# Layer 1 of a four-layer gated transformer: the low-rank pair merged into its weight, softmax products on GpSimd, values swapped by transfers

**Trace summary.** The page is one execution under the profiler, slowest core; times in us unless marked ns, Lnnn a source line. Parts: engine busy times, 40 slices in busy tenths (PEclk is TensorE's granted clock), DMA queues, the critical chain, the costliest instruction groups (busy, mean ns, idle before and its releaser), DMA issues.

```text
span 371.7 us, 4854 instructions; the slowest of 8 cores (366.9 to 371.7 us)
## 1 busy us (share of the span) xinstructions
PE 331.8 (89%) x1905; PEld 190.4 (51%) x1905; DVE 149.1 (40%) x297; ACT 132.3 (36%) x296; POOL 54.3 (15%) x65
## 2 busy tenths in 40 slices
PE   6799997976898778999899999988999898999996
PEld 2588864652354534534345445434875465444452
DVE  0468514556354191231777676203240037302110
ACT  2616434364333665203786514410123123221020
POOL 0616005065004000001543000000000000000000
PEclk9899997595799995999999999999999999999999
DMA  6999960008979590317666235433000594443800
GB/s 125 339 302 269 350 228 2 2 3 241 323 214 322 183 287 12 115 61 278 227 231 232 103 115 198 170 127 128 0 3 0 180 313 187 124 181 92 274 22 29
DMA packets 11703, 61.23 MB, mean 165 GB/s; under 512 B 1312, under 2 KB 2080, under 8 KB 6432
## 3 DMA queue, kind: packets, MB, share of 16 engines
q1 hardware_dynamic: 11680, 60.92, 50.3%
HBM read 60.65 MB, written 0.26 MB: 164 GB/s over the span
## 4 chain that ended last, share of the span: by engine, by line
PE 70%; DVE 14%; ACT 7%; issue 4%; DMA 2%; POOL 2%; SPq 0%; DVEq 0%; ACTq 0%
PE psum L331 45%; PE psum L413 7%; ACT area_a L947 6%; PE psum L352 4%; PE psum L671 2%; DMA area_b<-ctx_dram 2%; PE psum L429 2%; DVE area_a L1368 2%; PE psum L714 1%; DVE area_b L1379 1%; DVE area_a L1450 1%; POOL area_a L937 1%; DVE area_a L1448 1%; PE psum L494 1%; PE psum L402 1%
## 5 line engine op out<-in xcount | busy, mean ns | idle before, releaser
L947 ACT ACTIVATE area_a<-psum 128x128 f32<-128x128 f32 (+8 forms) x127 | 50.6, 422 | 148.0 <-PE psum L331 61.3
L331 PE MATMUL psum<-ring,area_a 128*128 128x512 f32 (+2 forms) x102 | 47.9, 614 | 3.3 <-ACT area_a L947 3.3
L331 PE MATMUL psum<-ring,xT 128*128 128x512 f32 (+2 forms) x100 | 41.1, 556 | 1.1 <-ACT xT L947 1.1
L879 POOL TENSOR_TENSOR ln_rstd<-ln_ve,minus_half 128x1 f32<-128x1 f32 (+1 forms) x11 | 7.0, 632 | 203.9 <-DVE ln_ve L1276 203.9
L413 PE MATMUL psum<-area_ar 128*128 128x512 f32 x96 | 32.2, 465 | 0.0
L331 PEld LDWEIGHTS psum<-ring,area_a 128*128 128x128 f32 (+1 forms) x102 | 19.1, 196 | 25.2 <-issue 24.5
L331 PE MATMUL psum<-area_ar 128*128 128x512 f32 x96 | 24.5, 414 | 4.9 <-DVE area_ar L1300 4.9
L331 PE MATMUL psum<-area_a,xT 128*128 128x512 f32 (+3 forms) x68 | 26.0, 524 | 2.8 <-ACT area_a L947 1.6
L331 PEld LDWEIGHTS psum<-ring,xT 128*128 128x128 f32 x100 | 18.3, 190 | 18.0 <-issue 12.6
L331 PE MATMUL psum<-ring,ctx_own 128*128 128x512 f32 (+2 forms) x56 | 26.3, 606 | 0.9 <-DVE area_b L1379 0.9
L352 PE MATMUL psum<-consts 128*128 128x512 f32 x58 | 26.7, 597 | 0.0
(11 more groups left out here) (162 smaller groups left out, 431.5 us busy)
## 6 DMA issues: line engine op xcount, KB each, us to landing
ring<-stream_dram SPq DMA_DIRECT2D x25, 1024.0 KB, 6.1
area_a<-stream_dram SPq DMA_DIRECT2D x10, 1024.0 KB, 6.5
area_b<-f_dram SPq DMA_DIRECT2D x6, 1024.0 KB, 14.7
ring<-stream_dram SPq DMA_DIRECT2D x5, 768.0 KB, 4.2
area_b<-ctx_dram SPq DMA_DIRECT2D x4, 512.0 KB, 9.8
area_a<-stream_dram SPq DMA_DIRECT2D x2, 768.0 KB, 4.1
area_b<-f_dram SPq DMA_DIRECT2D x2, 704.0 KB, 11.2
area_b<-l0w_dram SPq DMA_DIRECT2D x4, 256.0 KB, 9.1
```

The source lines that it names most:

```text
L331: mm = nc.tensor.matmul(dst, lhs, rhs, start=first and n == 0, stop=last and n == len(terms) - 1)
L879: nc.gpsimd.tensor_tensor(ln_rstd[:, at:at + n], ln_ve[:, at:at + n], minus_half[:, 0:n], ALU.pow).then_inc(rstd_ready, 1)
L947: return nc.scalar.activation(dst, src, function, **kw)
```

**Old kernel.**

| what | before |
|---|---|
| median of 3 runs | 372.9 us (372.87 to 384.71) |
| the profiled execution's own time | 373.46 us |
| its span, slowest core | 371.7 us |
| spans of the 8 cores | 366.9 to 371.7 us |
| TensorE matmul, busy | 331.8 us (89%) |
| VectorE, busy | 149.1 us (40%) |
| ScalarE, busy | 132.3 us (36%) |
| GpSimd, busy | 54.3 us (15%) |
| chain that ended last | TensorE 70%, VectorE 14%, ScalarE 7% |
| transfers | 61.23 MB, 165 GB/s in the mean |

**Computes.**

```python
# x: (16, 64, 512), ctx: (16, 64, 512)
...
# layer 1, attention: 32 query heads on 8 key/value heads of 16
q, k, v = ln(x) @ Wq, ctx @ Wk, ctx @ Wv
x = x + tanh(g_xattn[1]) * (softmax(q k^T / sqrt(16)) v) @ Wo
# layer 1, feed-forward: 512 -> 512, with 16 low-rank pairs of rank 16
def _L1_ffn_ref(x, W, bias, A, Bf, coeffs, scales):
    out = jnp.einsum('bsd,od->bso', x, W) + bias
    xa = jnp.einsum('bsd,erd->ebsr', x, A)
    w = coeffs * scales
    upd = jnp.einsum('ebsr,eor,e->bso', xa, Bf, w)
    return out + upd
x = x + tanh(g_ffn[1]) * _L1_ffn_ref(ln(x), ...)
# layer 2, attention: 32 query heads on 8 key/value heads of 128,
# queries and keys RMS-normalised; then a feed-forward with ternary weights
...
```

**Patch.**

`f1_turn` and `f1_merge` compute W + A^T diag(coeffs * scales) B on the chip: the two halves of A are turned on TensorE, ScalarE scales them, and each of four 128-row blocks of the merged weight is the sum of three products in one bank (two of the low-rank pair, and the identity times W). They stand between the layer-1 scores and the output product. The feed-forward is then one product with the merged weight; its bias, times the gate, is added to X ahead of it. The softmax multiply of groups 0 to 2 is done by GpSimd, that of group 3 by VectorE. The second half of the layer-2 values is computed behind the feed-forward, the keys of layer 2 are turned behind `turn_x(4)`, and the swapped values come by four transfers within SBUF, which stand in the queue ahead of the piece `l2q6`.

```diff
-LN_WARM = {1: 0, 2: 0, 3: 5, 4: 4, 5: 4, 6: 3, 7: 4}
+LN_WARM = {1: 0, 2: 0, 3: 0, 4: 0, 5: 4, 6: 3, 7: 4}
...
-    queue += pieces("l2v0", "l2v1") + f2("u2", "d2") + pieces("l1o", "f1ab", "f1w")
+    queue += pieces("l2v0", "f1ab") + f2("u2", "d2") + pieces("f1w", "l1o", "l2v1")
...
+    at = queue.index(("ring", "l2q6"))
+    queue[at:at] = [("swap", 0), ("swap", 1)]
...
@@ TensorE @@
+            def f1_turn(c):
+                w = weights("f1ab")
+                dst = gemm.fill(pe, ("f1at", c))
+                for kc in range(KC):
+                    mm = nc.tensor.transpose(dst[:, kc * P:(kc + 1) * P], w[:, kc * F1_ER + c * P:kc * F1_ER + (c + 1) * P], ident)
+                mm.then_inc(gemm.ready, 1)
+
+            def f1_merge(kc, parts=range(3)):
+                ab, w = weights("f1ab"), weights("f1w")
+                for c in range(2):
+                    gemm.copied(pe, ("f1at", c))
+                key = ("f1w", kc)
+                dst = quad.fill(pe, key) if parts[0] == 0 else quad.bank(key)
+                terms = [(f1["at"][:, c, kc * P:(kc + 1) * P], ab[:, KC * F1_ER + c * D:KC * F1_ER + (c + 1) * D]) for c in range(2)]
+                terms.append((ident, w[:, kc * D:(kc + 1) * D]))
+                mm = product(dst, [terms[i] for i in parts], parts[0] == 0, parts[-1] == 2)
+                if parts[-1] == 2:
+                    mm.then_inc(quad.ready, 1)
+
+            f1_turn(0)
             dst = [quad.fill(pe, ("l1s", g)) for g in range(4)]
...
-            l2_rows(gemm, "v", 1)
-            l2_swap(0)
-            l2_swap(1)
-            l2_turn_keys(0)
-            l2_turn_keys(1)
-            for g in range(4):
+            f1_turn(1)
+            def l1_turn(g):
                 dst = turn.fill(pe, ("l1t", g))
...
+            f1_merge(0)
+            l1_turn(0)
+            f1_merge(1)
+            l1_turn(1)
+            f1_merge(2, range(0, 1))
+            l1_turn(2)
+            l1_turn(3)
+            f1_merge(2, range(1, 2))
             dst = gemm.fill(pe, "l1o")
...
+            f1_merge(2, range(2, 3))
             w = weights("l1o")
...
+            f1_merge(3)
+            read_by("f1ab", quad)
+            read_by("f1w", quad)
             turn_x(3)
-            w = weights("f1ab")
-            dst = gemm.fill(pe, "f1a")
+            dst = gemm.fill(pe, "f1y")
             turned(3)
-            for c in range(2):
-                mm = product(dst[:, c * P:(c + 1) * P], [(w[:, kc * F1_ER + c * P:kc * F1_ER + (c + 1) * P], xT[:, kc, :]) for kc in range(KC)])
-            mm.then_inc(gemm.ready, 1)
-            ww = weights("f1w")
-            dst = gemm.fill(pe, "f1y")
-            product(dst, [(xT[:, kc, :], ww[:, kc * D:(kc + 1) * D]) for kc in range(KC)], last=False)
-            gemm.copied(pe, "f1a")
-            product(dst, [(l1["xa"][:, c, :], w[:, KC * F1_ER + c * D:KC * F1_ER + (c + 1) * D]) for c in range(2)], first=False).then_inc(gemm.ready, 1)
+            for kc in range(KC):
+                quad.copied(pe, ("f1w", kc))
+            product(dst, [(xT[:, kc, :], f1["w"][:, kc, :]) for kc in range(KC)]).then_inc(gemm.ready, 1)
+            l2_rows(gemm, "v", 1)
...
             turn_x(4)
+            l2_turn_keys(0)
+            l2_turn_keys(1)
             turned(4)
-            for half in range(2):
-                turn.copied(pe, ("l2kt", half))
-                gemm.copied(pe, ("l2vs", half))
             attention(2, l2, L2_HD, L2_KV, l2_p_ready, l2_o_read)
...
@@ transfers @@
+                elif kind == "swap":
+                    l2_v_ring(name).copied(sp, ("l2v", name))
+                    js = slice(4 * name, 4 * name + 4)
+                    for b in range(2):
+                        here, there = slice(b * S, (b + 1) * S), slice((1 - b) * S, (2 - b) * S)
+                        sp.dma_start(l2_vs[here, js, :], l2_v[there, js, :]).then_inc(l2_vs_in, 16)
...
@@ GpSimd @@
+            for g in range(3):
+                d, rs = l1["d"][:, g, :, :], l1["rs"][:, g, :]
+                pool.wait_ge(l1_rs_ready, g + 1)
+                nc.gpsimd.tensor_tensor(d, d, rs.unsqueeze(2).to_broadcast([P, 8, S]), ALU.mult).then_inc(l1_p_ready, 1)
...
@@ ScalarE @@
-            for g in range(4):
-                quad.copied(act, ("l1s", g))
-                ...
-                if g == 0:
-                    l2_rows(gemm, ("l2v", 1), l2_v, 1)
-                if g in (1, 2):
-                    l2_rows(gemm, ("l2vs", g - 1), l2_vs, g - 1)
...
-                    l2_turned_keys(g - 1)
...
+            def f1_turned(c):
+                if c == 0:
+                    act.wait_ge(er_ready, 1)
+                evacuate(gemm, ("f1at", c), f1["at"][:, c, :], gemm.filled(act, ("f1at", c)), scale=er_w[:, c:c + 1])
+            def f1_merged(kc):
+                evacuate(quad, ("f1w", kc), f1["w"][:, kc, :], quad.filled(act, ("f1w", kc)))
...
+            f1_turned(0)
+            f1_turned(1)
+            l1_exps(0)
+            l1_exps(1)
+            l1_exps(2)
+            l1_exps(3)
+            f1_merged(0)
+            l1_turned(0)
+            f1_merged(1)
+            l1_turned(1)
+            l1_turned(2)
+            l1_turned(3)
             evacuate(gemm, "l1o", l1["o"].rearrange("p r n -> p (r n)"), gemm.filled(act, "l1o"))
+            f1_merged(2)
             f2_abs("l1")
+            f1_merged(3)
             turned(3)
...
             turned(4)
+            act.wait_ge(qk_ready, 1)
+            l2_turned_keys(0)
+            l2_turned_keys(1)
+            l2_rows(gemm, ("l2v", 1), l2_v, 1)
...
@@ VectorE @@
-                softmax_back(l1["d"][:, g, :, :], l1["sm"][:, g, :], l1["rs"][:, g, :], 8, S, l1_p_ready)
+                if g < 3:
+                    link(V.tensor_reduce(out=l1["sm"][:, g, :], in_=l1["d"][:, g, :, :], axis=AX.X, op=ALU.add))
+                    V.reciprocal(l1["rs"][:, g, :], l1["sm"][:, g, :]).then_inc(l1_rs_ready, 1)
+                else:
+                    softmax_back(l1["d"][:, g, :, :], l1["sm"][:, g, :], l1["rs"][:, g, :], 8, S, l1_p_last)
...
+            V.tensor_scalar(l1["gb"], param("f1_bias"), tanh_g[:, 5:6], None, ALU.mult).then_inc(f1_gb_ready, 1)
             add_to_x(gemm, "l1y", tanh_g[:, 1:2])
             layer_norm(3)
-            src = gemm.filled(dve, "f1y")
-            V.tensor_tensor(l1["y"], src, param("f1_bias"), ALU.add).then_inc(gemm.out("f1y"), 1)
-            gemm.copied(dve, "f1y")
-            link(V.scalar_tensor_tensor(out=X[:, :], in0=l1["y"], scalar=tanh_g[:, 5:6], in1=X[:, :], op0=ALU.mult, op1=ALU.add))
+            dve.wait_ge(f1_gb_ready, 1)
+            dve.wait_ge(xn_ready, T + 6)
+            link(V.tensor_tensor(X[:, :], X[:, :], l1["gb"], ALU.add))
+            add_to_x(gemm, "f1y", tanh_g[:, 5:6])
             layer_norm(4)
```

More of the change, by code:

```diff
@@ L239, in build @@
         l1, a1 = carve(area_a, {"k": (2, P), "vt": (P,), "v": (OWN_B, 4, 2 * L1_HD), "q": (L1_REP, P), "d": (4, 2 * L1_REP, S),
-                                "pt": (4, L1_REP, P), "o": (L1_REP, P), "xa": (2, P), "y": (D,),
+                                "pt": (4, L1_REP, P), "o": (L1_REP, P), "gb": (D,),
                                 "mx": (4, 8), "sm": (4, 8), "rs": (4, 8)}, a0)
@@ L246, in build @@
         l0_v, l0_out = l0o["v"], l0o["out"]
+        f1, a1f = carve(area_a, {"at": (2, D)}, a1)
+        assert a1f <= 12 * TOK
+        m, _ = carve(area_a, {"w": (KC, D)}, 12 * TOK)
+        f1.update(m)
         l2, a5 = carve(area_a, {"q": (L2_KV, REP, P), "qs": (2, REP, L2_HD), "d": (2, REP, S), "pt": (2, 2, P), "o": (2, REP, P), "sq": (REP, L2_HD),
@@ L283, in build @@
         l2_k_meaned, l2_rk_ready, l2_ks_ready, qk_ready = (sem(n) for n in ("l2_k_meaned", "l2_rk_ready", "l2_ks_ready", "qk_ready"))
-        l1_exp, l1_p_ready = sem("l1_exp"), sem("l1_p_ready")
+        l1_exp, l1_rs_ready, l1_p_ready, l1_p_last = (sem(n) for n in ("l1_exp", "l1_rs_ready", "l1_p_ready", "l1_p_last"))
+        l2_vs_in, f1_gb_ready = sem("l2_vs_in"), sem("f1_gb_ready")
         l2_squared, l2_meaned, l2_rq_ready, l2_shifted, l2_exp, l2_p_ready, l2_o_read = (sem(f"l2_{n}") for n in ("squared", "meaned", "rq_ready", "shifted", "exp", "p_ready", "o_read"))
@@ L514, in l2_rows @@
                     read_by(f"l2{m}{half}", ring_)
[L516 to L520, removed]
             def l2_turn_keys(half):
@@ L590, in _ @@
                         mm.then_inc(quad.ready, 1)
-            l2_rows(gemm, "v", 1)
-            l2_swap(0)
-            l2_swap(1)
-            l2_turn_keys(0)
-            l2_turn_keys(1)
-            for g in range(4):
+            f1_turn(1)
+            def l1_turn(g):
                 dst = turn.fill(pe, ("l1t", g))
-                pe.wait_ge(l1_p_ready, g + 1)
+                if g < 3:
+                    pe.wait_ge(l1_p_ready, g + 1)
+                else:
+                    pe.wait_ge(l1_p_last, 1)
                 d = l1["d"][:, g, :, :].rearrange("p a k -> p (a k)")
@@ L616, in _ @@
```

(52 more changed lines are left out.)

**Predicted.** It took one serial chain in layer 1 to bound the kernel, with TensorE waiting for VectorE. Terms won sum to 10.3 us, two come back (0.9, 1.0), leaving 8.4: 372.9 becomes 364.5 us, 8 in 10 between 361.5 and 368.5.

**After the run.** The kernel now needs 2.3% less time.

The kernel now takes 363.96 us (median of 4 runs, 363.47 to 365.19) against 372.88 us. The ratio is 0.977, 95% interval 0.974 to 0.980: 8.9 us, or 2.3%, faster.

What follows compares the result with a forecast made beforehand.

Steps and rivals of the forecast that it cites:

- one serial chain: Layer 1: softmax passes of VectorE, transposes, value products, output product, normalisation, second feed-forward, normalisation; claimed to bound the kernel there.
- the fold: Layer-1 second feed-forward: its 7.19 us become one product of 3.69, 3.5 us won.
- the clock: TensorE, filled with merge products, keeps its clock: value products 2.61 us halve (1.3 won), output product 5.35 becomes 3.69 (1.7).
- Three multiplies to GpSimd: Layer-1 softmax: three VectorE multiplies of 0.70 us each leave the chain, 2.1 us won.
- One merge term ahead of the value products: Layer 1: a quarter of 3.69 us of merging stands ahead of the value products, costing 0.9 us.
- the bias pass: Layer-1 second feed-forward: its bias pass of 0.70 us leaves the chain.
- The warm-up passes that ended too late: From the output product's end to the next product: 5.3 us with warm-up passes of 4.29; without them 1.0 us won.
- The keys' turning on the chain: Layer-2 keys' turning, 1.04 us, now between the normalisation and the first query product, costing 1.0 us.
- The layer-2 values in the place of warm-up passes: Second half of the values takes the place of warm-up passes, so it costs nothing.
- The swap's transfers: Swap of the values by transfers: some 40 us until its first reader.
- The way to a slower kernel: Clock stays half through the stage, merges and other products double, layer 2 some 10 us later: 383 us; slower: 0.05.

**Why the prediction was right.**

The prediction was 364.5 us; 363.96 was measured. Its reading was that one serial chain through the layer-1 softmax, the feed-forward and two normalisations sets the time there, and that several terms leave it. That holds. The main cause is that this chain, from the first score product of layer 1 to the first query product of layer 2, shortened from 40.35 us in the median core to 31.04, and that nothing was given back behind it. No one term is most of it. The largest is the fold: with the pair computed apart again, and all merges kept, the chain took 34.48 us, 3.4 more. The second is the clock: three passes that nobody reads, put among the probabilities' transposes of the old kernel, brought its chain from 40.35 to 37.35 us.

Term by term, from the two traces:

- Three multiplies to GpSimd, forecast 2.1 us: VectorE's part fell from 11.63 to 9.45 us, 2.2; with the multiplies put back on VectorE the new kernel's chain took 33.15 us on two cores, 2.1 more. What the forecast did not see is that this needs the layer-2 work to be moved out of the softmax. In the old kernel with those three passes, the multiplies on GpSimd brought only 0.7 us, because ScalarE's copies of the layer-2 keys stood ahead of its exponentials. The forecast had no such condition; the change happened to meet it.
- The clock, forecast 1.3 us in the value products and 1.7 in the output product. The total of 3.0 is what the three passes alone brought, but not all in these places: 1.7 in the output product, 0.9 in the value products and 0.45 in the last transposes (1.08 us before, 0.63 with the passes). In the kernel before the value products took 2.67 us on every core, the output product 3.67 us on two and 5.4 to 6.1 on six.
- One merge term ahead of the value products, forecast to cost 0.9 us. The term itself takes that, and 0.1 more behind them, but it gives 0.7 back: while it runs, ScalarE copies the last turned probabilities, for which the value products wait otherwise. At the full clock these took 1.75 us with nothing ahead of them (old kernel with the three passes) and 1.02 behind the term. So its price is 0.3 us, and the chain without the pair's products in the merges was 0.17 us shorter on three cores.
- The feed-forward as one product, forecast 3.5 us, and the bias pass, 0.7: 3.4 and 0.7.
- The warm-up passes that ended too late, forecast 1.0 us: 0.8.
- The keys' turning on the chain, forecast to cost 1.0 us: 0.6. Its 1.09 us begin when ScalarE has copied the first half of the turned X, and so cover the copy of the second half, for which the old kernel's first product had to wait.
- The layer-2 values in the place of warm-up passes, forecast to cost nothing: TensorE was free at 158.59 us for a normalised half that was there 0.2 us before, so nearly nothing. The swap's transfers, issued by 163.1 us and some 7 us under way, had about 30 us to spare before their first reader at 201.86 us.

The fold, the clock and the multiplies were each tested by a run; the bias, the warm-up passes and the keys are read from the two traces alone. The two costs that were priced too high, by 0.6 and 0.4 us, account for the 0.9 us between the forecast sum, 8.4 us, and the 9.3 of the trace. That the kernel's time came within 0.6 us of the forecast is in part chance: the chain gained 0.9 us more than was forecast, and the moment at which the slowest core reaches it moves the kernel's time by as much (1.4 us later than before in the profiled execution). The way to a slower kernel, a clock at half all through the stage, did not come: it read 1.00 on all eight cores from 125 to 155 us.

The Trainium skill's page "TensorE: Matmul & The Clock Gate", section "What's actually happening", says that the clock depends on "how busy the PE has been recently" and has the levels 1.2 and 2.4 GHz; the traces agree: the granted clock was 0.50 at the value products of the kernel before, and 1.00 there once three passes filled TensorE's waits among the transposes.

**What to carry to other kernels.**

Where a chain of vector work leaves a matrix engine with short waits, useful products for a later step (here a weight merged ahead of time) fill it, take work off the chain behind, and keep the clock; price all three apart, since three passes that nobody reads brought a third of this gain by the clock alone. A product on the chain costs less than its length where its reader would wait for a copy anyway: 0.3 us here for one of 0.9. A multiply moved to another engine is worth what the next engine in the chain lets through: 0.7 us with ScalarE's queue in the old kernel's order, 2.1 to 3.7 in the new one's. A warm-up of fixed length that ends after its wait is a cost, and real work that must be done anyway is a better one.

**What was not expected of the hardware.**

TensorE's clock fell without any long idle time. In the kernel before it waited 1.1 us at most between the transposes, yet the granted clock went from 1.00 to 0.68, and to 0.50 from 141 to 146 us:

```profile
133.00:137.00 4.00, 3.18 (x16) 1.65 (x14) 3.86 (x8) 3.23 (x7) 0.00 (x0) 1.00 0.90 250
137.00:141.00 4.00, 1.91 (x9) 1.33 (x10) 3.55 (x7) 2.65 (x5) 0.00 (x0) 0.68 0.65 240
```

With the same waits the eight cores of one execution took different ways. With the new kernel's multiplies put back on VectorE, TensorE waited 1.26 and 0.91 to 0.92 us ahead of the last transposes on every core; the clock stayed at 1.00 on two of them, whose chain took 33.15 us, and fell on the six others, with 34.7 to 34.8 us. What decides isn't shown. After the change all cores took 31.03 to 31.05.

A GpSimd multiply of 128x512 with a broadcast factor took 1.04 us, VectorE's 0.69. Where the two met, in the kernel after, VectorE's was longer:

```profile
138.33 1.04 POOL L973 TENSOR_TENSOR area_a<-area_a 128x512 f32<-128x512 f32 x1 [1.06 <-DVE area_a L1521]
...
139.08 0.84 DVE L1511 TENSOR_TENSOR area_a<-area_a 128x512 f32<-128x512 f32 x1
```

The overlap lasts from 139.08 to 139.37 us and the multiply took 0.84 us, and 0.84 to 0.85 on all eight cores; in the kernel before, with GpSimd multiplies put in and GpSimd's last one ended at 137.73 us, it took 0.69 (138.23 us). VectorE's passes of the same size that overlapped GpSimd with one operand in PSUM took 0.69 us in the kernel after, as without an overlap (134.62 and 136.73 us). The Trainium skill's page "SBUF — State Buffer", section "SBUF: two separate sides", says that a VectorE operation with two inputs in SBUF and a GpSimd operation that reads SBUF hold a shared pair of ports by turns, the other blocked; the trace agrees in direction, with 0.15 us lost of an overlap of 0.29 and nothing lost with an operand in PSUM. No run isolates the mechanism.
